# Key pages of two sequences, loaded in pairs between the stores of two QKV iterations

## What was changed

The sixteen pages of sequence 0 are issued in pairs, one pair behind each of the eight stores of the fifth iteration, and those of sequence 1 in the same way in the tenth, the last one for queries and keys. Each pair reads its own two page numbers. The pages of later sequences go on being loaded by `load_pages`.

```diff
+            def load_some_pages(b, c, first):
+
+                few = NPP // BODY
+                _, page = nc.values_load_multi_w_load_instructions(
+                    pages_all[0:1, b * NPP + first:b * NPP + first + few], engines=[SP_ENGINE], min_val=0,
+                    max_val=PAGES - 1)
+                for j in range(few):
+                    sp.dma_start(kt[:, c, first + j], kcache[bass.ds(page[j], 1)].rearrange("o d n -> (o d) n"))\
+                      .then_inc(s_k[c], 16)
+
...
                     store(i, n)
-                    if isinstance(i, int) and i == GROUP_ITERS - 1 and n % GT == 2:
-                        load_pages(n // GT, n // GT)
+                    if isinstance(i, int) and i >= GROUP_ITERS - 1:
+                        b = 0 if i == GROUP_ITERS - 1 else 1
+                        load_some_pages(b, b, n * (NPP // BODY))
```

## What the kernel has to compute

```python
x = x + _L0_cond_ref(x, adapter_ids, weight)        # w = weight[adapter_ids]; einsum('bsi,boi->bso')
# layer 1, attention: 32 query heads, 8 key heads, D = 128
q = rope(rmsnorm(x @ Wq.T)); k = rope(rmsnorm(x @ Wk.T)); v = x @ Wv.T
kc = k_cache[block_table].reshape(bsz, L, HK, D)    # 16 pages of 32 keys a sequence
vc = v_cache[block_table].reshape(bsz, L, HK, D)
k_all = concatenate([kc, k], axis=1); v_all = concatenate([vc, v], axis=1)
scores = where(valid, einsum('bqhd,bkhd->bhqk', q, k_all) * SCALE, -1e30)
o = einsum('bhqk,bkhd->bqhd', softmax(scores), v_all)
x = x + einsum('bse,de->bsd', o, Wo)
x = x + _L2_cond_ref(x, subjects, weights)          # a small matrix for each sequence
x = x + _L3_cond_ref(x, language_ids, W, Wr, A, B)  # linear layer and gated LoRA experts
return x
```

## Baseline

| | before |
|---|---|
| median of three runs | 1349.25 us |
| lowest and highest run | 1340.32 and 1356.73 us |
| span of the profiled execution | 1349.0 us |
| PE (TensorE) busy | 1234.5 us, 92% |
| DVE (VectorE) busy | 964.5 us, 71% |
| ACT (ScalarE) busy | 835.3 us, 62% |
| POOL (GpSimd) busy | 685.6 us, 51% |
| mean DMA rate | 220 GB/s |
| kt<-kcache, 512 loads of 128 KB, median to landing | 4.2 us |

### Its profile

How to read it: one execution, slowest core, us unless ns; L and a number is a source line. 1 busy time by engine, 2 the same in 40 slices (tenths; PEclk the granted TensorE clock), 3 DMA queues, 4 the chain that set the end, 5 groups by cost and what they waited for, 6 DMA issues and landing times.

```text
span 1349.0 us, 27955 instructions
## 1 busy us (share of the span) xinstructions
PE 1234.5 (92%) x8104; PEld 1077.2 (80%) x8104; DVE 964.5 (71%) x2000; ACT 835.3 (62%) x1758; POOL 685.6 (51%) x661
## 2 busy tenths in 40 slices
PE   2889998899999999989999999999898989699998
PEld 0567786688779999989898998989898988588873
DVE  6367886688518988989898988889898952233362
ACT  2156687688638777777777777777777752222310
POOL 0246788788404666767576766667576720000000
PEclk9889999999999999999999999999999999799999
DMA  8999658754443868686877878677868764655101
GB/s 344 412 341 324 247 174 253 251 172 147 138 136 112 278 223 281 228 281 222 283 239 252 270 237 278 218 264 237 290 202 279 250 193 164 194 146 154 34 1 62
DMA packets 205693, 297.13 MB, mean 220 GB/s; under 512 B 17444, under 2 KB 165284, under 8 KB 197540
## 3 DMA queue, kind: packets, MB, share of 16 engines
q1 hardware_dynamic: 186306, 228.27, 50.9%
q0 software_dynamic: 18432, 67.12, 14.4%
q10 hardware_dynamic: 866, 0.79, 0.2%
HBM read 249.98 MB, written 46.14 MB: 220 GB/s over the span
## 4 chain that ended last, share of the span: by engine, by line
PE 36%; POOL 26%; issue 20%; DMA 5%; SPq 4%; DVE 4%; ACT 3%; POOLq 1%; DVEq 0%; ACTq 0%
PE proj_ps L811 15%; POOL probs L586 14%; PE acc L923 10%; POOL vt L540 9%; DMA vt<-vcache,v_now 3%; PE acc L960 2%; PE l_ps L799 2%; PE o_ps L895 2%; PE turn_ps L821 2%; POOL v_now L535 1%; PE s_ps L871 1%; SPq L360 1%; SPq L517 1%; DMA o_raw<-o_scratch 1%; PE pt_ps L881 1%
## 5 line engine op out<-in xcount | busy, mean ns | idle before, releaser
L586 POOL TENSOR_TENSOR probs<-probs,inverse 128x544 f32<-128x544 f32 x256 | 280.5, 1096 | 269.2 <-DVE inverse L1141 264.3
L895 PE MATMUL o_ps<-probs_t,vt 128*128 128x128 f32 x2560 | 333.2, 278 | 44.3 <-DMA vt<-vcache,v_now 43.5
L895 PEld LDWEIGHTS o_ps<-probs_t,vt 128*128 128x128 f32 x2560 | 308.9, 193 | 51.0 <-issue 25.6
L1122 DVE TENSOR_TENSOR k_lo<-kt,k_hi 128x544 fp32r<-128x544 f32 x256 | 339.5, 1326 | 1.5 <-ACT k_hi L690 1.5
L733 ACT ACTIVATE probs_t<-pt_ps 128x640 f32<-128x640 f32 x256 | 180.4, 705 | 162.3 <-PE pt_ps L881 162.1
L741 ACT ACTIVATE probs<-probs,low 128x544 f32<-128x544 f32 x256 | 189.5, 740 | 0.3 <-DVE low L1144 0.3
L1144 DVE CUSTOM_DVE_ANT_0 probs<-s_ps,mask 128x544 f32<-128x544 f32 x256 | 180.8, 706 | 9.1 <-PE s_ps L871 9.1
L881 PE MATMUL pt_ps<-const,probs 128*128 128x128 f32 x1280 | 183.8, 275 | 0.1
L811 PE MATMUL proj_ps<-w_hi,x1t_hi 128*128 128x512 f32 x384 | 163.0, 425 | 13.4 <-DVE x1t_lo L1051 9.8
L540 POOL DMA_INDIRECT vt<-vcache,v_now x128 | 164.2, 1283 | 20.5 <-issue 7.8
L871 PE MATMUL s_ps<-k_hi,q_hi 128*128 128x288 f32 (+1 forms) x512 | 169.3, 331 | 3.5 <-DVE low L1144 3.1
(11 more groups left out here) (103 smaller groups left out, 2020.3 us busy)
## 6 DMA issues: line engine op xcount, KB each, us to landing
kt<-kcache SPq DMA_DIRECT2D x512, 128.0 KB, 4.2
w_sb<-w SPq DMA_DIRECT2D x33, 1024.0 KB, 10.9
w_raw<-wqkv SPq DMA_DIRECT2D x22, 1024.0 KB, 6.0
qk_scratch<-staged SPq DMA_DIRECT2D x80, 256.0 KB, 3.1
q_raw<-qk_scratch SPq DMA_DIRECT2D x32, 512.0 KB, 4.8
o_scratch<-o_sb SPq DMA_DIRECT2D x31, 512.0 KB, 4.5
o_raw<-o_scratch SPq DMA_DIRECT2D x7, 2048.0 KB, 12.0
wo_raw<-wo SPq DMA_DIRECT2D x8, 1024.0 KB, 5.1
```

Source lines behind the costliest of these rows:

```text
L586: pool.tensor_tensor(probs[:, r, 0:KEYS], probs[:, r, 0:KEYS], inverse[:, r:r + 1].to_broadcast([P, KEYS]), ALU.mult)\
L895: last = pe.matmul(o_ps[n % 2][:, 0:P], vt[:, c, j, hk * D:(hk + 1) * D], probs_t[:, n % 2, j * P:(j + 1) * P], start=(j == 0), stop=(j == ...
L1122: dve.tensor_tensor(k_lo[:, r].rearrange("d (a b) -> d a b", b=PSIZE), kt[:, c, :, hk * PSIZE:(hk + 1) * PSIZE], k_hi[:, r].bitcast(F32).r ...
```

## On the chip

New time over old: 0.9939, so faster.

The changed kernel takes 1339.6 us (median of 20 runs, 1329.5 to 1350.2), beside 1347.45 us for the kernel before (20 runs). The ratio is 0.9939, with a 95% interval of 0.9916 to 0.9963: 5.0 to 11.3 us less. Timed a second time, the ratio was 0.9968 (0.9934 to 1.0001), an interval that no longer excludes an equal time.

What follows compares the result with a forecast made beforehand. TensorE was taken to bound the QKV stage, stopping only around the page bursts. Waits of 10.1 us plus 1.6 us of clock, less 1 and 2 us, gave 8 to 9 us saved: 1341 us, range 1331 to 1349 us.

Steps and rivals of the forecast that it cites:

- The cause: Fifth iteration, QKV stage: SyncE held almost 15 us per page burst keeps back stores; ScalarE, then TensorE wait, 10.1 us.
- The gain in the burst stretch: Around the two page bursts, loading in pairs was to recover 8 to 9 us, carried to the end.
- 10.1 us of waits: Stretch of the two bursts: TensorE's five stops, mostly at turn_ps for staged, counted as recoverable.
- 1.6 us of lowered clock: Fifth iteration: about 1.6 us recoverable from the granted clock, which fell to 0.67 for 5 us.
- 1 us of other waits off: Fifth iteration: about 1 us subtracted from the recoverable time because it lies before the first burst.
- 2 us left for shared transfers: Fifth iteration: 2 us of waiting was to remain, since gathers, weights, stores and pages still share it.
- The step that failed: the tenth iteration: The second 2 MB moves to the tenth iteration, where transfers have room; nothing is added to TensorE.
- The prediction's way to a loss: Both iterations: number reads of some 2 us a pair delay stores, losing some 6 us each: about 1352 us; no separate chance.
- The total: Whole kernel: 1341 us, a gain of 0.6%; chance of within 1% 0.74, faster by over 1% 0.22.

## Afterwards

### Why the prediction was right, and where it wasn't

**The cause: SyncE was held; the transfers alone stopped nothing.** The prediction was that SyncE, reading sixteen page numbers and issuing sixteen loads, keeps back the stores of four staged buffers for almost 15 us, so that ScalarE and then TensorE stop. This holds. TensorE's waits for staged copies were 10.1 us before and 4.0 us after the change. With each burst replaced by a single DMA of 2 MB that reads no page numbers and holds SyncE for 0.6 us, they were 4.1 us, at DMA shares of 1.0 to 1.1 and up to 400 GB/s. With bursts of an eighth of the bytes but holds of 20.4 and 21.9 us they were 18.3 us, at a DMA share under 0.4 once the loads were being issued, and the kernel took 1.2% longer than before. The transfers add to a hold through the landing of the first store behind it. In all six holds of the kernel before, of the one with the second burst moved to the seventh iteration and of the one with small loads, hold and landing together were 15.7 to 17.1 us more than TensorE's wait, which ran from 1.3 to 7.5 us. With holds of 14.1 and 14.8 us and landings of 4.6 and 5.8 us the kernel before was 3.0 and 3.6 us past that lead; issued in pairs, SyncE's work between two stores is 2.1 us, far below it.

The Trainium skill says in "DMA: Bandwidth & Descriptors", section "Issuing engines are not separate DMA queues", that the time on the sequencer to initiate a DMA is usually small relative to the DMA itself. For a single page load the trace agrees: 0.5 to 0.6 us of issue in a burst, and a median of 4.2 us to landing. It doesn't carry over to sixteen of them, whose issues add up on SyncE: 8.1 and 9.5 us, and 14.1 and 14.8 us with the number reads, for 2 MB that by an estimate at the 340 GB/s of the crowded stretches would be 6 us.

**The gain in the burst stretch.** The prediction summed 8 to 9 us: 10.1 us of waits, 1.6 us of lowered clock, 1 us of other waits off and 2 us left for shared transfers. From the fifth iteration's weight issue to the last of the ninth the kernel takes 133.7 us in place of 141.3, which is 7.6 us less. Waits gave 6.1 us; the clock no longer falls to 0.67 there. What stays is 4.0 us in five waits of at most 0.9 us; the 2 us that the prediction left for it were put down to shared transfers. That was wrong: the kernel with one DMA for each burst moves 4 MB of pages there, twice as much, and shows 4.1 us. The trace puts ScalarE's wait for GpSimd's rstd, 8.6 us in seven times in that stretch, ahead of it; no run changed GpSimd's gathers, so this is only argued, and why these waits come stays open.

**The step that failed: the tenth iteration.** The prediction let the pages of the second sequence move there at no cost, since the DMA engines had room. They had; SyncE hadn't. The prediction's way to a loss was number reads of some 2 us a pair; they took 1.2 us, so SyncE kept pace with 3.2 us units. But a unit's store and pair take 2.5 us, and at the end of the stage the last three staged copies come within 4.1 us, with the first value store behind them in SyncE's program. It went out 4.6 us after the last staged copy had ended, against 0.5 us before. The transfers didn't add to this: ScalarE could go on 2.5 us after that store's issue, against 3.1 us before. TensorE waited 6.1 us in place of 2.7 and ran on at a granted clock of 0.82 to 0.84 for two stretches of 10 us, where before it was one such stretch, at 0.83. From the last weight issue to the third sequence's query load this took 4.3 us more. With the pairs of the second sequence in the seventh iteration the wait was 2.7 us again, in both profiles, and that stretch 80.9 and 80.2 us in place of 85.3 and 85.4.

**The total.** The prediction was 1341 us, 0.6% less; measured were 1339.6 us and 0.6%, and 0.3% when timed again. In the profiles the net gain up to early attention is only 3.3 us (7.6 less 4.3). The 7.85 us between the medians therefore aren't all accounted for. The single profile of before was already 2.6 us later at the fifth iteration, and the attention stage, whose code is the same but for the counts of a wait, took from 628.8 us (in the second profile of the changed kernel, 631.9 in the first) to 637.9 us (with 2 MB at once) between the third and the last query load. So the total came out as forecast with one term nearly right, one missed, and a rest that these profiles can't assign. That it came within 1.4 us of the forecast is in part luck.

### What to carry to other kernels

Count the time of the engine that issues DMAs like that of any other engine: number reads and issues for each load, against how far its buffers let the consumers run ahead of its next store. Here four buffers gave a lead of some 16 us, of which the landing of the late store takes 3 to 6 us. A burst that held the issuing engine for longer than the rest stopped the pipeline even where the transfers had room. Spread loads out or merge them, and look at what stands behind them in the same program, above all where a stage ends and its last stores come close together.

### What the runs showed of the hardware that was not expected

- One DMA of 2 MB from sixteen pages was issued in 0.55 and 0.59 us, where sixteen loads of a page each took 8.1 to 10.4 us to issue, and TensorE waited no longer with it than in the changed kernel, though the transfer itself took 10.4 and 14.4 us to land.
- The issue hardly depends on the bytes: 32 loads of 8 KB took 15.18 us, 0.47 us each, at a DMA share of about a quarter; a pair of 128 KB loads mostly took 0.85 us, 0.43 us each.
- Reading sixteen page numbers took SyncE 5.3 to 6.8 us, reading two 1.2 us in most pairs.
- The attention stage, from the third to the last query load, took 631.9 and 628.8 us in two profiles of the changed kernel, 635.6 and 630.7 us in two with the second sequence's pairs in the seventh iteration, and up to 637.9 us in another kernel. Differences of 3 to 9 us beside an effect of 8 us mean that a single span can't judge the change.
